# A mixture-of-experts stage beside a state-space stage: where the squares of 32 matrices run, and how a finished chunk is handed over

### Which function is being tuned?

```
x = x + L0_attn(layernorm(x))                       # 4 x 1024 tokens of 128
# layer 0, experts: two of eight per token
logits = tokens @ router_w.T;  topv, topi = top_k(logits, 2);  w = softmax(topv)
for e in range(8): out += gate[:, e] * (gelu(tokens @ w1[e].T) @ w2[e].T)
x = x + out
# layer 1, state space: norm, product, convolution of 4 taps, recurrence over 1024 steps
h = rmsnorm(layernorm(x));  u = h @ Win + b_in;  u = conv(u) + conv_b
h_t = h_{t-1} A + u_t B;  y_t = h_t C;              # 256 channels, a 16x16 matrix A each
x = x + y @ Wout + b_out + layernorm(x)
x = x + L1_ffn(layernorm(x))
```

### Which lines change?

Four things:

- **Squares.** The functions move to a class `Squares`, and the two semaphores of the copies become one (`copied`). Sets 0 to 21 run at the end of `attention_phase`: five before the last chunk's rows are transposed, three before its counts, fourteen after them. There they alternate between two halves of the banks `score` and `av`, so that set m waits for the copies of set m-2 (`turns=2`). Sets 22 to 39 run in ticks 33 to 50, with one pair of banks as before (`turns=1`); their copies stand in the middle of ScalarE's next tick.
- **Hand-over.** New numbers in the table: the sums and statistics at 15, the inverse roots at 16 (first in GpSimd's tick), the shift at 17 (first in VectorE's tick), `tokens` at 18, the transpose and the first product at 19, the taps of VectorE at 21 to 23. There are 52 ticks. VectorE makes both sums; GpSimd's is gone. The two inverse roots become one instruction of 128x8.
- **Tags.** The aside copy of the tags (L2205) is gone; `kept_of` reads them in the fetched rows. The ring has five buffers, and a buffer is given free by `kept_of` and not by `columns_of`: VectorE waits until the block's output is written and then signals.
- `columns_of` no longer waits for `outs`.

```diff
-        FETCHED_BACK, MIXED, STATED, SCALED, TURNED, INPUT, KEPT_IN, CONVOLVED = 18, 15, 16, 17, 18, 19, 20, 22
+        FETCHED_BACK, STATED, ROOTED, SCALED, TURNED, INPUT, CONVOLVED = 17, 15, 16, 18, 19, 19, 21
         TICKS = CONVOLVED + 2 + PERIOD * (CHUNKS - 1) + 1
...
+        LATE = TICKS - 1 - (NSQUARES - SQUARED_FIRST[-1])
...
+SQUARED_FIRST = (5, 8, 22)
...
 # attention_phase, TensorE
+            squares_of(0, SQUARED_FIRST[0])
             rows_turned(LAST)
             logits_of(LAST, proj[1])
+            squares_of(SQUARED_FIRST[0], SQUARED_FIRST[1])
             pe.wait_ge(s["put"], at(LAST - 1, PLACED, SUMS_READ))
             counted(LAST, proj[0])
+            squares_of(SQUARED_FIRST[1], SQUARED_FIRST[2])
...
 # attention_phase, ScalarE
             spread(LAST - 1)
+            squares_kept(0, SQUARED_FIRST[0])
             rows_of(LAST)
             sorted_columns(LAST)
+            squares_kept(SQUARED_FIRST[0], SQUARED_FIRST[1])
             spread(LAST)
+            squares_kept(SQUARED_FIRST[1], SQUARED_FIRST[2])
...
 # mixed_space_phase, GpSimd
-            def mixed(c):
-                pool.wait_ge(back_in[c % 2], 32 * (c // 2 + 1))
-                chunk = slice(c * WIDE, (c + 1) * WIDE)
-                pool.tensor_tensor(xs[:, chunk], xs[:, chunk], back[0][:, chunk], ALU.add).then_inc(s["added"], 1)
...
-                pool.tensor_tensor(of.both[:, tiles], of.wide_var[:, tiles], of.mhalf[:, tiles], ALU.pow)
-                front.power(pool, c, tiles)
+                pool.wait_ge(front.moments, at(c, 7, 7))
+                pool.tensor_tensor(of.pair(of.inverse, tiles), of.pair(of.spreads, tiles), of.pair(of.mhalves, tiles), ALU.pow
+                                   ).then_inc(front.rstd_ready, 1)
...
             for t in range(TICKS):
+                if due(t, ROOTED) is not None:
+                    deviations(due(t, ROOTED))
                 if t < BLOCKS:
                     sent_back(t)
...
-                if due(t, STATED) is not None:
-                    deviations(due(t, STATED))
-                if due(t, MIXED) is not None:
-                    mixed(due(t, MIXED))
...
 # VectorE
             def columns_of(n):
                 dve.wait_ge(s["turned"], n + 1)
                 dve.wait_ge(s["hid"], n + 1)
-                if n >= BODY:
-                    dve.wait_ge(s["outs"], n - 1)
                 dve.tensor_copy(cols[n % 2], turn).then_inc(s["cols"], 1)
-                dve.tensor_copy(tag4[:, n % BODY], by_row(rows[n % BODY])[:, :, D:TAGGED]).then_inc(s["rows_read"], 1)
...
                 kept.then_inc(s["outs"], 1)
+                dve.wait_ge(s["outs"], n + 3)
+                dve.sem_inc(s["rows_read"], 1)
 
             def mixed(c):
                 chunk = slice(c * WIDE, (c + 1) * WIDE)
+                dve.wait_ge(back_in[c % 2], 32 * (c // 2 + 1))
+                dve.tensor_tensor(xs[:, chunk], xs[:, chunk], back[0][:, chunk], ALU.add).then_inc(s["added"], 1)
                 dve.wait_ge(s["added"], 2 * c + 1)
```

More of the change, by code:

```diff
@@ L87, in __init__, with pair @@
         self.stats = S.sb("stats", 6 * TILES)
-        self.mean, self.var, self.vpe, self.rstd, self.mhalf, self.apart, self.wide_var, self.both = (
-            S.sb(n, TILES) for n in "mean var vpe rstd mhalf apart wide_var both".split())
+        self.mean, self.var, self.apart = (S.sb(n, TILES) for n in "mean var apart".split())
+        self.spreads, self.inverse, self.mhalves = (S.sb(n, 2 * TILES) for n in "spreads inverse mhalves".split())
+        self.vpe, self.wide_var = (self.spreads[:, k * TILES:(k + 1) * TILES] for k in range(2))
+        self.rstd, self.both = (self.inverse[:, k * TILES:(k + 1) * TILES] for k in range(2))
+        self.mhalf = self.mhalves[:, 0:TILES]
+    def pair(self, t, tiles):
+        return t[:, :].rearrange("p (k n) -> p k n", k=2)[:, :, tiles]
     def of_chunk(self, dve, xs, i):
@@ L338, in spread, with squares_kept @@
                 act.activation(odds[:, :], apart[:, :], ACT.Exp).then_inc(s["sort_cols"], 1)
+            def squares_kept(begin, end):
+                for m in range(begin, end):
+                    squares.kept(act, m, *squares_at(m))
             def step(i, p, last=False, sorts=True, weighs=True):
@@ L619, in outputs_turned, with squares_of @@
                 mm.then_inc(s["ytr"], 1)
+            def squares_of(begin, end):
+                pe.wait_ge(s["zeroed"], 11)
+                for m in range(begin, end):
+                    squares.multiplied(pe, m, *squares_at(m), turns=2)
             def combined(i):
@@ L1591, in first_vectors, with __init__, multiplied, kept @@
             pool.tensor_copy(row[:, :, 0:1], table[:, :, STATES:STATES + 1])
-def mixed_space_phase(nc, xs, of, W1, W2, table, sorted_rows, powers, scratch, results):
+class Squares:
+    def __init__(self, S, powers):
+        self.b3, self.c3 = powers.b3, powers.c3
+        self.product, self.copied = (S.sem(n) for n in "product copied".split())
+    def multiplied(self, pe, m, bank_b, bank_c, turns):
+        k, q = divmod(m, NT)
+        n = 2 ** k
+        if m >= turns:
+            pe.wait_ge(self.copied, m - turns + 1)
+        for left, right, bank in ((self.c3, self.b3, bank_b), (self.b3, self.c3, bank_c)):
+            for k_, g in enumerate(range(SETS[q].start, SETS[q].stop)):
+                for part in ROWS:
+                    mm = pe.matmul(bank[part, k_ * (n + HALF):(k_ + 1) * (n + HALF)], left[part, g, n:n + HALF],
+                                   right[part, g, 0:n + HALF], start=True, stop=True)
+        mm.then_inc(self.product, 1)
+    def kept(self, act, m, bank_b, bank_c):
+        k, q = divmod(m, NT)
+        n = 2 ** k
+        act.wait_ge(self.product, m + 1)
+        act.activation(self.b3[:, SETS[q], n:2 * n + HALF], wide(bank_b[:, 0:SET * (n + HALF)], SET), ACT.Copy)
+        src = wide(bank_c[:, 0:SET * (n + HALF)], SET)
+        if k < LEVELS - 1:
+            act.activation(self.c3[:, SETS[q], n:2 * n + HALF], src, ACT.Copy).then_inc(self.copied, 1)
+        else:
+            act.activation(self.c3[:, SETS[q], n:2 * n], src[:, :, 0:n], ACT.Copy)
+            act.activation(self.c3[:, SETS[q], REACH + 1:REACH + 1 + HALF], src[:, :, n:n + HALF], ACT.Copy
+                           ).then_inc(self.copied, 1)
+SQUARED_FIRST = (5, 8, 22)
+def mixed_space_phase(nc, xs, of, W1, W2, table, sorted_rows, powers, squares, scratch, results):
     with ExitStack() as ctx:
@@ L1606, in mixed_space_phase @@
         HB = HID0 // P
-        BODY = 4
+        BODY, RING = 4, 5
         cut = [0]
@@ L1612, in lent @@
             return H[:, cut[0] - width:cut[0]]
-        rows = [lent(2 * TAGGED) for _ in range(BODY)]
+        rows = [lent(2 * TAGGED) for _ in range(RING)]
         cols, w1, w2 = ([lent(GROUP) for _ in range(2)] for _ in range(3))
@@ L1812, in output_of @@
                 mm.then_inc(s["outp"], 1)
-            def squares(m):
-                k, q = divmod(m, NT)
-                n = 2 ** k
-                if m:
-                    pe.wait_ge(s["lev_b"], m)
-                    pe.wait_ge(s["lev_c"], m)
-                for left, right, bank in ((c3, b3, squares_b), (b3, c3, squares_c)):
-                    for k_, g in enumerate(range(SETS[q].start, SETS[q].stop)):
-                        for part in ROWS:
-                            mm = pe.matmul(bank[part, k_ * (n + HALF):(k_ + 1) * (n + HALF)], left[part, g, n:n + HALF],
-                                           right[part, g, 0:n + HALF], start=True, stop=True)
-                mm.then_inc(s["lev_mm"], 1)
             def columns(i):
@@ L1847, in _ @@
             for t in range(TICKS):
+                if due(t, TURNED) is not None:
+                    columns(due(t, TURNED))
                 if t + 2 < BLOCKS:
@@ L1853, in _ @@
                     output_of(t)
[L1854 to L1861 removed]
+                for h in range(HALVES):
+                    if due(t, INPUT + h) is not None:
+                        input_product(due(t, INPUT + h), h)
+                if squares_due(t) is not None:
+                    squares.multiplied(pe, squares_due(t), squares_b, squares_c, turns=1)
             pe.wait_ge(s["zeroed"], 1)
[L1864 to L1865 removed]
+            pe.wait_ge(squares.copied, NSQUARES)
             for q in range(2):
@@ L2318, in build @@
             sorting = Sorting(Scope(nc, until_spaced, "sorting"))
+            squares = Squares(Scope(nc, until_spaced, "squares"), powers)
             with ExitStack() as until_mixed:
```

88 lines of the change are left out of this document (36 added, 52 removed).

### Where does the old version spend its time?

One profiled execution on the slowest core, in us unless ns is written; L12 is line 12 of the kernel. 1 busy time (PEld: TensorE's weight loads), 2 busy tenths in 40 slices (PEclk: granted clock), 3 DMA queues, 4 the chain that ended last, 5 costly groups with the idle time before them and its releaser, 6 DMA issues. The chain is left out here.

```text
span 1020.2 us, 25008 instructions
## 1 busy us (share of the span) xinstructions
PE 867.4 (85%) x9254; PEld 730.8 (72%) x9254; DVE 540.7 (53%) x1574; ACT 453.2 (44%) x991; POOL 462.6 (45%) x491
## 2 busy tenths in 40 slices
PE   4999999999998509977777469999977999999991
PEld 2777777777776508966666349999876679999991
DVE  4666657666576534444555557446376823222225
ACT  5545445454443004535554457442414453444443
POOL 3234353444444464655544410015503277677764
PEclk9999999999999758979888769999997999999995
DMA  7676700000000013322221110000014023322245
GB/s 251 232 282 266 300 23 8 13 16 8 18 13 17 22 45 83 106 75 74 65 66 28 42 21 4 3 4 2 1 31 180 17 73 80 88 81 89 86 114 165
DMA packets 72148, 78.78 MB, mean 77 GB/s; under 512 B 14285, under 2 KB 55892, under 8 KB 71536
## 3 DMA queue, kind: packets, MB, share of 16 engines
q1 hardware_dynamic: 61024, 59.02, 18.4%
q0 software_dynamic: 9152, 16.84, 4.8%
q10 hardware_dynamic: 1872, 1.58, 0.5%
HBM read 31.79 MB, written 47.64 MB: 78 GB/s over the span
## 5 line engine op out<-in xcount | busy, mean ns | idle before, releaser
L1733 POOL DMA_INDIRECT mixed<-ssm_H,ssm_target x78 | 77.4, 992 | 97.1 <-DVE ssm_H L2214 82.3
L449 POOL TENSOR_TENSOR attn_qd<-attn_qT,attn_qpow 128x512 f32<-128x512 f32 x32 | 51.3, 1602 | 130.5 <-DVE attn_qT L775 130.5
L1335 ACT ACTIVATE routed_hT<-routed_hid,routed_B 128x256 f32<-128x256 f32 x160 | 65.8, 471 | 81.0 <-PE routed_hid L1258 81.0
L1176 POOL DMA_INDIRECT results<-routed_outs,routed_target x80 | 78.5, 981 | 30.5 <-issue 16.5
L1161 POOL DMA_INDIRECT queue_in<-routed_XN,routed_slot x64 | 63.7, 995 | 45.3 <-DVE routed_slot L1436 22.3
L1270 PE MATMUL routed_outp<-routed_W,routed_hT 128*128 128x128 f32 x640 | 77.8, 275 | 0.0
L1258 PE MATMUL routed_hid<-routed_cols,routed_W 128*128 128x256 f32 x320 | 75.8, 380 | 0.5 <-DVE routed_cols L1484 0.5
L1270 PEld LDWEIGHTS routed_outp<-routed_W,routed_hT 128*128 128x128 f32 x640 | 74.7, 192 | 0.1
L439 POOL DMA_INDIRECT sorted_rows<-attn_sent_rows,attn_slot x56 | 57.2, 1022 | 18.3 <-issue 14.3
L1258 PEld LDWEIGHTS routed_hid<-routed_cols,routed_W 128*128 128x128 f32 x320 | 57.7, 190 | 6.9 <-ACT routed_shared L1314 0.7
L1824 PE MATMUL ssm_pb<-powers_XB,powers_XC 64*64 64x65 f32 (+4 forms) x640 | 31.8, 244 | 35.2 <-ACT powers_XC L2057 24.2
(11 more groups left out here) (339 smaller groups left out, 2263.1 us busy)
## 6 DMA issues: line engine op xcount, KB each, us to landing
sorted_rows<-attn_vacant SPq DMA_DIRECT2D x8, 2080.0 KB, 8.7
queue_in<-attn_empty SPq DMA_DIRECT2D x8, 645.0 KB, 7.2
routed_rows<-queue_in SPq DMA_DIRECT2D x40, 129.0 KB, 2.3
ssm_H<-sorted_rows SPq DMA_DIRECT2D x39, 130.0 KB, 2.1
results<-attn_zero SPq DMA_DIRECT2D x8, 512.0 KB, 8.2
ssm_turn_buf<-mixed SPq DMA_DIRECT2D x16, 256.0 KB, 3.3
routed_W<-m1w SPq DMA_DIRECT2D x2, 2048.0 KB, 10.2
xs<-x SPq DMA_DIRECT2D x8, 256.0 KB, 4.2
```

The costliest lines, as they stand in the source:

```text
L449: pool.tensor_tensor(wide(of_pair(qd, p)), wide(of_pair(qT, p)), qpow[:, p * P:(p + 1) * P].unsqueeze(1).to_broadcast([P, BATCH, P]), ALU. ...
L1176: pool.indirect_dma_start(results, bass.IndirectOffsetOnAxis(target[:, n:n + 1], 0), outs[t % KEPT_BACK][:, j * P:(j + 1) * P], None, boun ...
L1335: last = act.activation(hT[t % 2][:, m * GROUP:(m + 1) * GROUP], banks[q % 4][:, (m % 2) * GROUP:(m % 2 + 1) * GROUP], ACT.Silu, bias=B1[: ...
L1733: pool.indirect_dma_start(results, bass.IndirectOffsetOnAxis(target[:, 2 * q + j:2 * q + j + 1], 0), outs[q][:, j * P:(j + 1) * P], None, ...
```

### How long did it take before?

| | us |
|---|---|
| median of 3 runs | 1023.79 (1021.31 to 1026.02) |
| the profiled execution | 1022.04 |
| its span | 1020.2 |
| TensorE busy | 867.4 (85%) |
| VectorE busy | 540.7 (53%) |
| ScalarE busy | 453.2 (44%) |
| GpSimd busy | 462.6 (45%) |

### What did the forecast say?

TensorE was taken to bound plain ticks, and the chain of root, shift, tokens and copies the hand-over ticks. Terms -10.5 - 31 + 11 + 1 = -29.5 against 1022.0 gave 992.5, forecast as 993 us, range 974 to 1014.

### Did it help?

The changed kernel takes 969.6 us (median of four runs, 968.2 to 970.8); the kernel before, beside it, 1022.6 (1019.7 to 1026.0). The profiled execution took 969.8 us, its span is 968.0.

What follows compares the result with a forecast made beforehand.

Steps and rivals of the forecast that it cites:

- Ticks 0 to 15: First 16 ticks: GpSimd's two indirect DMAs set 2.55 us per tick, 40.8 us instead of 51.3, a gain of 10.5.
- The open load: VectorE's tick: load of the expert's number no longer runs beside the scaling, 0.75 us in all with the wait.
- Ticks 16 to 38: Hand-over rounds: VectorE sets 17.2 us plus 1.3 for TensorE's half clock, 100 us instead of 130.9, a gain of 31.
- The tail: Last block to transposes: twelve serial sets of squares, 36 to 56 us, taken as 46 against 34.7, a cost of 11.
- The start: End of the attention stage: squares in TensorE's gaps, some perhaps at half clock, cost 1 us, bounds -2 and +4.
- TensorE stays at full clock: Rival, whole kernel: full clock throughout, rounds of 17.2 us, tail 36, start 0, in all 975 us; chance 0.15.
- Half clock everywhere: Rival, whole kernel: TensorE at half clock, rounds of 20.5 us, tail 56, start +4, in all 1017 us; chance 0.17.
- VectorE's new copy is held: Rival, ticks 0 to 15: weight copy meets GpSimd's DMA issue, each tick loses 0.29 us, in all 998; chance 0.07.
- Sums late: Rival, rounds: VectorE's sums wait for fetched data, 7 us late leaves rounds at 24 us, in all 1037; chance 0.06.

Runs made afterwards that it cites:

- run 1: The changed kernel with all 40 sets of squares kept in the mixture, one in each of ticks 0 to 39, as before; 971.3 us.
- run 3: The changed kernel with SyncE instead of VectorE waiting for the written output, so the load of the expert's number runs beside the scaling; 959.2 us.
- run 11: The changed kernel with only the table of squares of run 9, the load of the expert's number left open; 967.5 us.
- Run 2: The kernel before with only its squares moved as in the change, but ScalarE's copies of the late sets left behind `tokens`; 1003.7 us.
- run 9: The changed kernel with the expert's load hidden as in run 3 and a new table of squares, 25 sets beside the last sort; 949.9 us.
- run 4: The changed kernel with the 18 late sets of squares begun six ticks earlier, in tick 27 instead of 33; 962.7 us.
- Run 10: The kernel of run 9 with two products of constants added on TensorE in each of ticks 39 to 51; 948.9 us.
- run 5: The changed kernel with two products of constants, changing no output, added on TensorE in each of ticks 16 to 32; 964.7 us.

### Why was the prediction too high?

The profiled execution was forecast at 992.5 us and took 969.8. Of these 22.7 us, 11.0 are in ticks 16 to 38, 9.0 in the tail, 0.6 in ticks 0 to 15, 1.0 ahead of the first cast and 1.1 behind the transposes, where I had put no change. All errors go the same way, so none hides another.

**Ticks 0 to 15: right.** 40.8 forecast, 40.2 measured, for the reason given: GpSimd's DMAs 1.27 us apart, which runs 1 and 3 bear out: with the squares back in them these ticks take 53.5 us, and with VectorE's wait gone still 40.0. The open load was priced at 0.75 with the wait; the copy comes 0.87 behind the scaling instead of 0.07, so 0.80.

**Ticks 16 to 38: the mechanism right, the term too small (-31, measured -42).** VectorE sets the rounds (runs 3 and 11), TensorE stands 3.7 us where I had "some 4". Three things were mis-sized. First, I counted 5.5 rounds. The last half has two plain ticks (4.45 us) and I charged it 9.2, as if it had half of the long tick: 4.8 us, and an error that the trace of before could have shown. Second, the first round took 14.9, not 16.5; 1.3 of these 1.6 are the half clock that I had charged it too, and its clock is 1.00. Third, I charged each of the other four rounds 1.3 us for half clock behind TensorE's stop, 18.5 in all; two of them are so (18.4, 18.5), two aren't (16.1, 16.7): 4.4 us. In one TensorE's stop was only 1.98 us and the clock stayed, in the other it fell and cost VectorE 0.8 us. Together 10.8 of the 11.0.

**The tail: the step that failed (+11, measured +2).** The bound was named rightly: the chain of squares and copies, then the 32 small products. So was a set: 2.3 us at full clock, 2.26 measured. What failed is "I take 46", between 36 at full and 56 at half clock. I leaned on the clock of the earlier trace rows, 0.63, of an old tail with two sets in it, in which TensorE stood for tokens and these for the shift:

```profile
584.13 1.12 PE L1834 MATMUL ssm_pb<-powers_ident,ssm_hn 128*128 128x128 f32 x4 [6.87 <-ACT ssm_hn L2070]
```

In the new one TensorE's longest stop is 1.02 us and the clock stays at 1.00. By the runs it takes both, squares in the tail and no long wait ahead of them. Run 2 has fourteen sets there, behind the old hand-over: stops of 6.67 and 2.52 us, a clock of 0.78, 49.3 us. Runs 1, 9 and 4 have the new hand-over, but two, four and seven sets there (the changed kernel thirteen): their longest stops are 3.54, 3.15 and 3.15 us, their clocks 0.72, 0.66 and 0.89. This is the stop of run 9:

```profile
529.94 1.12 PE L1881 MATMUL ssm_pb<-powers_ident,ssm_hn 128*128 128x128 f32 x4 [3.15 <-ACT ssm_hn L2101]
```

Run 10 puts a filler in its place, has no stop over 0.78 us, and the clock is 1.00. So the clock that I carried over belonged to a tail with long stops; the change removes them, partly by the hand-over and the place of ScalarE's copies, partly by the very squares that it moves there.

**The start: +1 forecast, 0 measured.** Five sets fitted, then two at half clock (1.13 + 1.08 from 357.2) and the rest at full; TensorE was done at about 376, ahead of the first rows. That the difference is 0.0 is in part luck: the first cast of the edited kernels stands anywhere from 386.8 to 393.9 us, a wider spread than the term.

**The rivals.** "TensorE stays at full clock", 975 at a chance of 0.15, is nearest: tail 36 (measured 36.7), rounds 17.2 (16.1 at a clock of 0.98, and 16.0 to 16.5 at full clock in run 5). With the half round counted rightly it would have said 971. "Half clock everywhere" is out. "VectorE's new copy is held": in the first 16 ticks the copy takes 0.33 us on average and 0.29 at its least, far from the lost 0.29 per tick, though in two of the sixteen ticks it takes 0.56. "Sums late": the first sum waited for its data in none of these rounds, and once behind them, 0.63 us at 521.3.

### What carries over to other kernels?

A clock read in one stretch belongs to the work and the stops in that stretch: when an edit changes either, price what is left at full clock first, and ask only then whether a stop of the same length remains. When the engine that sets a loop's pace is another one, work for TensorE that fills its stop can cost less than nothing (in the stretches of runs 1, 4 and 5), and moving it away can cost what it frees. Count a part of a loop's round by the ticks that are in it, not as a share of the mean round. Look for the small instruction that an engine reaches late and that two other engines wait for: its place in the order was worth 23 us here, the move of 22 sets of squares 17 with the old hand-over and about 2 with the new.
